# A language tower on eight cores: more of the entry's additions on TensorE, a waiting second tile of gathers, and one engine for the quantisations

## The chip, the cores and the metric

The kernel runs on one Trainium2 chip. Eight cores each compute one of eight sequences, with the same weights and no exchange between them. Cores 0 to 3 form die 0, cores 4 to 7 die 1. The metric is device time in microseconds of the slowest core. Each core has TensorE (PE; its weight loads are shown as PEld), VectorE (DVE), ScalarE (ACT), GpSimd (POOL) and SyncE (SP, which here only issues transfers).

## The reference

For each of 8 sequences of 256 tokens, vocabulary 1024, in float32 unless said otherwise:

```python
# token model: four tables, one per context position (the token and the three before it), and a bias
h = b + sum(Wt[k][x[..., k]] for k in range(4))                    # 256 x 1024 per sequence
# tower on the normalised h: project to 128, four layers, project back to 1024
u = layernorm(h) @ Win.T + bin
for l in range(4):
    y = silu(layernorm(u) * ln1_w + ln1_b)
    u = u + sconv(y, phazor, last_conv) * sc_lin                    # a complex decaying scan over the sequence
    u = u + silu((layernorm(u) * ln2_w + ln2_b) @ W1.T + b1) @ W2.T + b2
h = h + (layernorm(u) * lnl_w + lnl_b) @ Wout.T + bout
# head: a quantised feed-forward on the normalised h, rounded to bf16
xs = bf16(layernorm(h)) * inv_smooth;  scale = max(|xs|) / 127;  q = clip(round(xs / scale))   # for gate and up
inter = bf16(clip(silu((qg @ w_gate.T) * sg * s_wgate) * ((qu @ w_up.T) * su * s_wup), -10, 10))
h = h + (quantised inter @ w_down.T) * si * s_wdown
```

## The kernel before

A core's 256 tokens are two tiles, t = 0 and 1, of 128 tokens, one on each partition. The work has three stages, and each engine runs an order written out by hand; semaphores carry every dependence between engines.

**Entry** (to about 46 us). GpSimd issues eight indirect transfers (`gather(t, k)`, L252), the 128 rows of 4 KB of tile t's context k, tile 0's four and then tile 1's four. VectorE meanwhile builds the scan's rotation table `rot` by doublings (`double_products`, `double_sums`, L831 to L853), each of which waits for the one before by the semaphore `prep_step` (`settled`). It adds contexts 1, 2 and 3 of a tile in SBUF (`add_context`, L862, two additions of 128x1024 for a tile). TensorE puts context 0 and the token bias into PSUM: `first_context` (L465) multiplies the gathered rows by the identity in fp32, `tok_bias` (L458) adds a bias row that was split into three bf16 parts and moved to `bias_rows` by a transfer (`bias_moved`). `embed_sum` (L869) adds both into `h0`. Then come the statistics of `h0` (L875, L885), TensorE's transposes (`embed_turn`, L482), ScalarE's copies (L328), and TensorE's projection to 128 columns (`project`, L491). The layernorm's mean is taken out afterwards with the column sums of Win (`win_total`, L471: eight matmuls with a matrix of -1). VectorE's `tower_input` (L903, L907) makes the tower's input of it. GpSimd computes every reciprocal root (`rstd`, L261), and VectorE makes a diagonal matrix of it (L896), with which TensorE transposes and scales a tile (L510). Filler matmuls, `keep_warm` (L597), stand at four places. The two tiles' first layer is written out instruction by instruction.

**Tower** (46 to 83 us): slots, in each of which one tile is in a convolution phase and the other in an MLP phase. `slot` gives their order on each engine. The change does not touch it.

**Head** (from 83 us), for each tile t and for gate and up (m = 0, 1): ScalarE normalises to `xb` (L392) and copies the residual (L398); VectorE multiplies by the smoothing vector (`smoothed`, L1062 and L1066), takes the absolute maximum (`largest`, L1072), and the scale and its reciprocal (L1077, L1082). `quantise(t, m)` multiplies by the reciprocal and adds a large number that rounds: on ScalarE for (0, 0) and (1, 1) (L404), on VectorE for (0, 1) and (1, 0) (L1088). TensorE transposes the rounded halves (L682), ScalarE copies them as bf16 (L410), and TensorE multiplies with the gate and up weights (L693). VectorE scales the gate (L1093), ScalarE applies silu (L415), VectorE multiplies and makes the inner activation (L1099 to L1132), which is quantised and multiplied with the down weights (L701, L710), scaled and added to the residual (L1137, L1141, GpSimd L307). Fillers, `keep_warm_head` (L602), stand ahead of the head and in the middle of it.

## Time and profile before

| what | us |
|---|---|
| median of 3 runs | 118.5 (118.05 to 118.91) |
| the profiled execution, its own time | 118.48 |
| its span, slowest core (core 3) | 116.4 |
| spans of die 0, cores 0 to 3 | 114.7, 115.6, 116.0, 116.4 |
| spans of die 1, cores 4 to 7 | 112.1, 112.4, 111.8, 112.5 |
| VectorE busy on core 3 | 86.9 (75%) |
| TensorE busy on core 3 | 84.8 (73%) |
| ScalarE, GpSimd busy on core 3 | 34.9 (30%), 31.6 (27%) |

The span is from the first to the last instruction of a core; what lies around it belongs to the time too. The page follows the chain of work that ended last backwards and gives each engine its share.
### The profile page before, as it was taken

The page shows a single profiled execution, that of the slowest core. Times are in us where ns is not written, and L with a number is a line of the kernel's source. Part 1 is how long each engine was busy: PE and PEld are TensorE (multiplying, and loading weights), DVE is VectorE, ACT ScalarE, POOL GpSimd, SP SyncE. Part 2 cuts the span into 40 slices and gives each one's busy share as a digit, 9 for nine tenths or more (in the row PEclk, how much of TensorE's full clock was granted, in tenths as well). Part 3 has the DMA queues.
Part 4 walks back from the last instruction along what each step waited for, and adds up shares of the span by engine and source line. Part 5 has one row for each costly group of instructions (what it writes and reads, how often), then busy time and mean ns, then how long its engine had stood idle before and what let it go on. Part 6 is the DMA issues. An engine that isn't in the chain of part 4 may idle for free.

```text
span 116.4 us, 1536 instructions; the slowest of 8 cores (111.8 to 116.4 us)
## 1 busy us (share of the span) xinstructions
PE 84.8 (73%) x506; PEld 60.3 (52%) x506; DVE 86.9 (75%) x298; ACT 34.9 (30%) x77; POOL 31.6 (27%) x51
## 2 busy tenths in 40 slices
PE   0399951099659679989999999999874647678530
PEld 0398220076349567968877887886522223233200
DVE  5884169999899666767695686736399999888791
ACT  4257000040040201222404031230557920983200
POOL 4778400030301324742331314221205000000440
PEclk9999999859999985999999999999999999999997
DMA  2589998779899894499999960000000000000054
GB/s 32 142 245 313 294 354 305 187 132 284 194 338 151 167 154 120 52 124 172 169 160 141 149 121 3 6 0 0 0 0 0 0 0 0 6 0 3 0 191 170
DMA packets 5768, 14.20 MB, mean 122 GB/s; under 512 B 1536, under 2 KB 1792, under 8 KB 5376
## 3 DMA queue, kind: packets, MB, share of 16 engines
q0 software_dynamic: 1584, 7.34, 29.1%
q1 hardware_dynamic: 3888, 6.72, 23.8%
q10 hardware_dynamic: 288, 0.04, 0.3%
q8 instruction: 4, 0.07, 0.2%
q14 instruction: 4, 0.03, 0.1%
HBM read 16.16 MB, written 1.05 MB: 148 GB/s over the span
## 4 chain that ended last, share of the span: by engine, by line
DVE 48%; PE 34%; issue 5%; another core or an unknown queue 4%; ACT 3%; POOL 2%; DMA 2%; DVEq 0%
PE psum L551 7%; PE psum L564 6%; PE psum L510 5%; PE psum L528 5%; DVE amax L1072 4%; DVE part L862 4%; PE psum L693 3%; DVE mv L885 2%; DVE st_row L880 2%; DVE part L1066 2%; PE psum L505 2%; DVE st_wide L875 2%; POOL rs L261 2%; DVE part L1062 2%
## 5 line engine op out<-in xcount | busy, mean ns | idle before, releaser
L261 POOL TENSOR_TENSOR rs<-mv,half_exp 128x1 f32<-128x1 f32 x22 | 13.4, 617 | 47.0 <-DVE mv L885 47.0
L564 PE MATMUL psum<-w,hid 128*128 128x128 f32 x64 | 9.9, 285 | 0.0
L510 PE MATMUL psum<-rdiag,n 128*128 128x128 f32 x36 | 8.1, 333 | 2.4 <-DVE rdiag L896 2.2
L551 PE MATMUL psum<-z,w 128*128 128x128 f32 x64 | 9.3, 288 | 0.5 <-ACT z L336 0.4
L336 ACT COPY z<-psum 128x128 f32<-128x128 f32 x8 | 2.1, 265 | 22.5 <-PE psum L510 22.5
L564 PEld LDWEIGHTS psum<-w,hid 128*128 128x128 f32 x64 | 8.2, 191 | 1.3 <-ACT hid L341 1.3
L551 PEld LDWEIGHTS psum<-z,w 128*128 128x128 f32 x64 | 7.7, 191 | 2.0 <-ACT z L336 1.9
L252 POOL DMA_INDIRECT part<-in_tok_table,tok_rows x8 | 7.8, 975 | 3.5 <-issue 1.9
L510 PEld LDWEIGHTS psum<-rdiag,n 128*128 128x128 f32 x36 | 5.8, 202 | 4.1 <-DVE rdiag L896 3.4
L307 POOL TENSOR_TENSOR part<-part,h 128x512 f32<-128x512 f32 x2 | 2.5, 1267 | 19.1 <-DVE part L1137 19.1
L482 PE MATMUL psum<-ident,h 128*128 128x128 f32 x16 | 3.2, 354 | 6.0 <-DVE h L869 6.0
L341 ACT ACTIVATE hid<-psum 128x256 f32<-128x256 f32 x16 | 6.1, 383 | 4.6 <-PE psum L551 4.1
L880 DVE BATCH_NORM_STATS2 st_row<-psum 128x6 f32<-128x128 f32 x16 | 4.8, 298 | 3.5 <-PE psum L528 2.3
L611 PE MATMUL psum<-ident,cols 128*128 128x128 f32 x16 | 3.8, 429 | 4.9 <-DMA lnl<-in_lnl 4.9
L265 POOL TENSOR_TENSOR sy<-y,rot 128x128 f32<-128x128 f32 x8 | 4.4, 554 | 9.8 <-ACT y L332 9.8
L920 DVE TENSOR_TENSOR cy<-y,rot 128x128 f32<-128x128 f32 x8 | 2.3, 292 | 6.0 <-ACT y L332 6.0
L482 PEld LDWEIGHTS psum<-ident,h 128*128 128x128 f32 x16 | 2.4, 182 | 7.8 <-DVE h L869 6.2
L505 PE MATMUL psum<-cols,ident 128*128 128x128 f32 x32 | 6.1, 306 | 0.0
L611 PEld LDWEIGHTS psum<-ident,cols 128*128 128x128 f32 x16 | 3.5, 330 | 4.9 <-issue 4.9
L332 ACT ACTIVATE y<-psum 128x128 f32<-128x128 f32 x8 | 2.2, 277 | 12.0 <-PE psum L510 11.5
L896 DVE TENSOR_SCALAR rdiag<-ident,rs 128x128 f32<-128x128 f32 x18 | 5.0, 278 | 0.9 <-POOL rs L261 0.5
L693 PE MATMUL psum<-wg,q_t 128*128 128x512 bf16 x16 | 3.8, 378 | 2.5 <-ACT q_t L410 2.5
(160 smaller groups left out, 206.3 us busy)
## 6 DMA issues: line engine op xcount, KB each, us to landing
w<-in_w SPq DMA_DIRECT2D x8, 256.0 KB, 6.0
wg<-in_wg POOLq DMA_DIRECT2D x1, 1024.0 KB, 10.4
wu<-in_wu POOLq DMA_DIRECT2D x1, 1024.0 KB, 16.6
wd<-in_wd POOLq DMA_DIRECT2D x1, 1024.0 KB, 22.9
...
```

What stands on the lines that cost most here:

```text
L252: g.indirect_dma_start(part[t][k][:, :], None, d["tok_table"].rearrange("k r v -> (k r) v"), bass.IndirectOffsetOnAxis(ap=tok_rows[:, t * ...
L261: g.tensor_tensor(rs[:, t, :], mv[:, t, 1:2], half_exp[:, 0:1], ALU.pow).then_inc(s("ln_rstd", t), 1)
L341: a.activation(hid[:, t, h * 2 * P:(h + 1) * 2 * P], psum[:, BANK_W1 + h, 0:2 * P], ACT.Silu).then_inc(s("hid_done", t), 1)
L482: last = t_.transpose(psum[:, PAIR_EMBED + h, k * P:(k + 1) * P], h0[:, t, b * P:(b + 1) * P], ident[:, :])
L505: t_.matmul(psum[:, bank, 0:P], ident[:, :], bias.to_broadcast([P, P]), start=True, stop=False, skip_group_check=True)
L510: return t_.matmul(psum[:, bank, 0:P], src[:, t, :], rdiag[:, t, :], start=False, stop=True, skip_group_check=True)
L528: last = t_.matmul(residual(t), src[:, t, :], diag[:, l, :], start=False, stop=False, skip_group_check=True)
L551: last = t_.matmul(psum[:, BANK_W1 + k // 2, k % 2 * P:(k % 2 + 1) * P], w1[:, l, k * P:(k + 1) * P], z[:, t, :], start=False, stop=True, ...
L564: last = t_.matmul(residual(t), hid[:, t, k * P:(k + 1) * P], w2[:, l, k, :], start=False, stop=(l == LAYERS - 1 and k == KF - 1), skip_gr ...
L611: last = t_.matmul(psum[:, bank, l * C:(l + 1) * C], src[:, l:l + 1].to_broadcast([P, P]), ident[:, :], start=(l == 0), stop=(l == n - 1), ...
L693: last = t_.matmul(psum[:, (BANK_UP if m else BANK_GATE)[t], :], q_t[m][t][:, k * P:(k + 1) * P], (wu if m else wg)[:, k, :], start=(k == ...
L880: v.bn_stats(st_row[:, t, 0:2, :], src).then_inc(s("ln_stats", t), 1)
```

## The change

At the entry, TensorE adds three contexts of tile 0 (0, 1 and 2) on top of the token bias, which is a single float row now (`tok_row`, loaded by a transfer of ScalarE's queue) times a row of ones; VectorE adds only context 3 together with PSUM. For tile 1 TensorE takes the bias as before and contexts 0 and 1, and VectorE adds contexts 2 and 3 to each other once. Each gather of tile 1 waits on GpSimd until the same one of tile 0 has landed. VectorE folds Win's eight blocks into one (`fold_win`), so that `win_total` is one matmul. The sums of the last doubling move behind tile 0's first norm, and GpSimd's first sine product waits for them (`rot_ready`). The first layer's MLP takes the order of a later slot: tile 1's tower input comes ahead of tile 0's second norm, and `conv_add` of tile 1 between the halves of the down product. The four fillers of the entry go.

In the head, ScalarE quantises all four; VectorE's scaling of tile 0's gate comes behind the last scale and reciprocal; the transposes of (1, 1) come between the two halves of gate product (1, 0); the five fillers in the middle go.

```diff
+            for k in range(ORDER):
+                gather(0, k)
+            for k in range(ORDER):
+                pool.wait_ge(gathered[0][k], 16)
+                gather(1, k)
             rstd(0, LN_EMBED)
             rstd(0, ln_conv(0))
+            pool.wait_ge(s("rot_ready"), 1)
             conv_sine(0, 0)
+            rstd(1, LN_EMBED)
...
+            def tok_float_bias(t):
+                pe.wait_ge(s("ones_ready"), 1)
+                pe.wait_ge(s("loaded_row"), 16)
+                for h in range(2):
+                    t_.matmul(psum[:, PAIR_FIRST[t] + h, :], ones_row[:, :], half(tok_row[:, :], h), start=True,
+                              stop=False, skip_group_check=True)
+            def context(t, k, start=False, stop=False):
+                pe.wait_ge(gathered[t][k], 16)
+                for h in range(2):
+                    last = t_.matmul(psum[:, PAIR_FIRST[t] + h, :], ident[:, :], half(part[t][k][:, :], h),
+                                     start=start, stop=stop, skip_group_check=True)
+                    if stop:
+                        last.then_inc(s("first_done", t), 1)
             def win_total():
-                for k in range(KV):
-                    last = t_.matmul(psum[:, BANK_SUMS, 0:C], minus_ones[:, :], win[:, k, :], start=(k == 0),
-                                     stop=(k == KV - 1))
-                last.then_inc(s("win_summed"), 1)
+                pe.wait_ge(s("folded"), 1)
+                t_.matmul(psum[:, BANK_SUMS, 0:C], minus_ones[:, :], win_folded[:, :], start=True, stop=True)\
+                    .then_inc(s("win_summed"), 1)
...
+            context(0, 0)
+            context(0, 1)
+            context(0, 2, stop=True)
             win_total()
-            for h in range(2):
-                first_context(0, h, start=True)
             pe.wait_ge(s("lnw_copied"), 3)
-            keep_warm(2)
-            pe.wait_ge(s("bias_moved"), 16 * BIAS_PARTS)
-            tok_bias(0, False).then_inc(s("first_done", 0), 1)
-            tok_bias(1, True)
-            keep_warm(1)
             for h in range(2):
                 embed_turn(0, h)
-            first_context(1, 0, stop=True)
+            pe.wait_ge(s("loaded_win"), 32)
             pe.wait_ge(s("sums_copied"), 1)
             project(0)
-            first_context(1, 1, stop=True).then_inc(s("first_done", 1), 1)
+            conv_bias(0, 0)
+            context(1, 0, start=True)
+            conv_turn(0, 0)
             seed(0)
-            conv_bias(0, 0)
-            conv_turn(0, 0)
-            keep_warm(1)
+            tok_bias(1)
+            context(1, 1, stop=True)
...
-            keep_warm_head(5)
             product(1, 0, 0)
+            turn_q(1, 1)
             product(1, 0, 1)
-            turn_q(1, 1)
...
+            def add_contexts(t, k):
+                for n in (k, k + 1):
+                    dve.wait_ge(gathered[t][n], 16)
+                tt(part[t][k + 1][:, :], part[t][k + 1][:, :], part[t][k][:, :], ALU.add).then_inc(s("added", t), 1)
             def embed_sum(t):
-                dve.wait_ge(s("first_done", t), 1)
-                dve.wait_ge(s("added", t), 2)
+                dve.wait_ge(s("added", t), 1) if t else dve.wait_ge(gathered[t][3], 16)
                 for h in range(2):
-                    tt(half(h0[:, t, :], h), half(part[t][1][:, :], h), psum[:, PAIR_FIRST[t] + h, :], ALU.add)\
+                    dve.wait_ge(s("first_done", t), h + 1)
+                    tt(half(h0[:, t, :], h), half(part[t][3][:, :], h), psum[:, PAIR_FIRST[t] + h, :], ALU.add)\
                         .then_inc(s("summed", t), 1)
+            def fold_win():
+                dve.wait_ge(s("loaded_win"), 32)
+                v.tensor_reduce(win_folded[:, :], win[:, :, :].rearrange("p k c -> p c k"), mybir.AxisListType.X,
+                                ALU.add).then_inc(s("folded"), 1)
...
+                    fold_win()
                 double_products(level)
                 double_sums(level)
-            add_context(0, 3)
             embed_sum(0)
             wide_stats(0, 0)
             wide_stats(0, 1)
             aggregate(0, LN_EMBED, 2)
             double_products(DOUBLINGS - 1)
-            double_sums(DOUBLINGS - 1)
-            add_context(1, 2)
             tower_input(0)
             conv_stats(0, 0)
             aggregate(0, ln_conv(0), 1)
             dve.wait_ge(s("lnw_copied"), 3)
             conv_centred(0, 0)
             conv_norm(0, 0)
-            add_context(1, 3)
+            double_sums(DOUBLINGS - 1)
+            settled()
+            dve.sem_inc(s("rot_ready"), 1)
+            add_contexts(1, 2)
             embed_sum(1)
...
             inverse(0, 1)
-            quantise(0, 1)
...
             inverse(1, 0)
-            quantise(1, 0)
             smoothed(1, 1)
             largest(1, 1)
-            gate_scaled(0)
             scale(1, 1)
             inverse(1, 1)
+            gate_scaled(0)
```

Three places show how the instructions move. The first is TensorE from tile 0's projection (`psum<-win,x_t`) to tile 1's transposes, before:

```order
L465 MATMUL psum<-part_0,ident 128x512 [waits gathered_1_0]
L491 MATMUL psum<-win,x_t 128x128 [waits x_copied_0,sums_copied]
L491 MATMUL psum<-win,x_t 128x128 x3
L491 MATMUL psum<-win,x_t 128x128 [waits x_copied_0]
L491 MATMUL psum<-win,x_t 128x128 x3
L465 MATMUL psum<-part_0,ident 128x512 [waits gathered_1_0]
L498 MATMUL psum<-hres,ident 128x128 [waits hres_ready_0]
L505 MATMUL psum<-cols,ident 128x128
L510 MATMUL psum<-rdiag,n 128x128 [waits norm1_done_0]
L597 MATMUL psum<-win,minus_ones 128x512
L482 MATMUL psum<-ident,h 128x128 [waits summed_1,x_copied_0]
```

and with the change (line numbers are those of the changed kernel):

```order
L511 MATMUL psum<-win,x_t 128x128 [waits x_copied_0,sums_copied,loaded_win]
...
L511 MATMUL psum<-win,x_t 128x128 [waits x_copied_0]
...
L525 MATMUL psum<-cols,ident 128x128
L484 MATMUL psum<-part_0,ident 128x512 [waits gathered_1_0]
L484 MATMUL psum<-part_0,ident 128x512
L530 MATMUL psum<-rdiag,n 128x128 [waits norm1_done_0]
L518 MATMUL psum<-hres,ident 128x128 [waits hres_ready_0]
L470 MATMUL psum<-bias_rows,bias_ones 128x512 [waits bias_moved]
L470 MATMUL psum<-bias_rows,bias_ones 128x512
L484 MATMUL psum<-part_1,ident 128x512 [waits gathered_1_1]
L484 MATMUL psum<-part_1,ident 128x512
L502 MATMUL psum<-ident,h 128x128 [waits summed_1,x_copied_0]
```

Both halves of tile 1's context 0 stand behind the projection now, context 1 is new, and tile 1's bias stands between them; the filler is gone.

The second is VectorE from the fourth doubling to the first scan (`cy`), before:

```order
L862 TENSOR_TENSOR part_1<-part_1,part_2 128x1024 [waits gathered_0_2,gathered_0_1]
...
L862 TENSOR_TENSOR part_1<-part_1,part_3 128x1024 [waits gathered_0_3,added_0]
L869 TENSOR_TENSOR h<-part_1,psum 128x512 [waits added_0,first_done_0]
L869 TENSOR_TENSOR h<-part_1,psum 128x512
...
L846 TENSOR_TENSOR rot_tmp<-rot,powers 128x512
...
L862 TENSOR_TENSOR part_1<-part_1,part_2 128x1024 [waits gathered_1_2,gathered_1_1]
L903 SCALAR_TENSOR_TENSOR hres<-win_sums,mv,psum 128x128 [waits ln_aggr_0,sums_copied,projected_0]
...
L896 TENSOR_SCALAR rdiag<-ident,rs 128x128 [waits ln_rstd_0]
L862 TENSOR_TENSOR part_1<-part_1,part_3 128x1024 [waits gathered_1_3,added_1]
L869 TENSOR_TENSOR h<-part_1,psum 128x512 [waits added_1,first_done_1]
L869 TENSOR_TENSOR h<-part_1,psum 128x512
L920 TENSOR_TENSOR cy<-y,rot 128x128 [waits y_done_0,radius_ready,prep_step]
```

and with the change:

```order
L884 TENSOR_REDUCE win_folded<-win 128x128 [waits loaded_win]
...
L879 TENSOR_TENSOR h<-part_3,psum 128x512 [waits first_done_0,gathered_0_3]
L879 TENSOR_TENSOR h<-part_3,psum 128x512 [waits first_done_0]
...
L858 TENSOR_TENSOR rot_tmp<-rot,powers 128x512
L918 SCALAR_TENSOR_TENSOR hres<-win_sums,mv,psum 128x128 [waits ln_aggr_0,sums_copied,projected_0]
...
L911 TENSOR_SCALAR rdiag<-ident,rs 128x128 [waits ln_rstd_0]
...
L849 TENSOR_SCALAR powers<-tiny 128x4
...
L865 TENSOR_TENSOR rot<-rot,rot_tmp 128x4x64
L871 TENSOR_TENSOR part_3<-part_3,part_2 128x1024 [waits prep_step,gathered_1_3,gathered_1_2]
L879 TENSOR_TENSOR h<-part_3,psum 128x512 [waits first_done_1,added_1]
L879 TENSOR_TENSOR h<-part_3,psum 128x512 [waits first_done_1]
L935 TENSOR_TENSOR cy<-y,rot 128x128 [waits y_done_0,radius_ready]
```

The fold takes the place of tile 0's first addition, the second one is gone, and of tile 1's two additions one is left, behind the last doubling's sums and the first diagonal.

The third is ScalarE in the head, from tile 1's `xb` to its last copy ahead of the second silu, before:

```order
L392 ACTIVATE xb<-psum,shift,rs 128x512 [waits shift_done_1]
L392 ACTIVATE xb<-psum,shift,rs 128x512
L398 COPY h<-psum 128x512 x2
L410 ACTIVATE q_t_0<-psum,small 128x512 [waits turned_0] x2
L415 ACTIVATE sl<-gs 128x512 [waits gs_done_0]
L410 ACTIVATE q_t_1<-psum,small 128x512 [waits turned_1] x2
L404 ACTIVATE part_1<-part_1,small,qr 128x1024 [waits rounded_1,qr_done_1]
L410 ACTIVATE q_t_1<-psum,small 128x512 [waits turned_1] x2
L415 ACTIVATE sl<-gs 128x512 [waits gs_done_1]
```

and with the change:

```order
L401 ACTIVATE xb<-psum,shift,rs 128x512 [waits shift_done_1]
L401 ACTIVATE xb<-psum,shift,rs 128x512
L413 ACTIVATE part_1<-part_1,small,qr 128x1024 [waits rounded_0,qr_done_0]
L407 COPY h<-psum 128x512 x2
L419 ACTIVATE q_t_0<-psum,small 128x512 [waits turned_0] x2
L413 ACTIVATE part_0<-part_0,small,qr 128x1024 [waits qr_done_1]
L419 ACTIVATE q_t_1<-psum,small 128x512 [waits turned_1] x2
L424 ACTIVATE sl<-gs 128x512 [waits gs_done_0]
L413 ACTIVATE part_1<-part_1,small,qr 128x1024 [waits rounded_1,qr_done_1]
L419 ACTIVATE q_t_1<-psum,small 128x512 [waits turned_1] x2
L424 ACTIVATE sl<-gs 128x512 [waits gs_done_1]
```

The quantisations `part_1<-part_1` of tile 0 and `part_0<-part_0` of tile 1 are new here, and the silu (`sl`) of tile 0 stands behind tile 1's first `q_t` instead of ahead of it.

## Rows read from the trace of the kernel before

**Rows 1.** The page: its first row, and the chain that ended last by engine.

```profile
span 116.4 us, 1536 instructions; the slowest of 8 cores (111.8 to 116.4 us)
...
DVE 48%; PE 34%; issue 5%; another core or an unknown queue 4%; ACT 3%; POOL 2%; DMA 2%; DVEq 0%
```

**Rows 2.** Spans of the cores: the median of each die.

```profile
die 0 (median of its cores): 115.8 us, clock 0.966
die 1 (median of its cores): 112.3 us, clock 0.971
```

**Rows 3.** Order of time, VectorE, core 3, entry: start, us, what [idle <- releaser].

```profile
12.46 0.16 DVE L836 TENSOR_TENSOR powers<-tiny 128x4 f32<-128x4 f32 x1 [2.35 <-remote]
...
15.41 0.17 DVE L831 TENSOR_TENSOR tiny<-powers 128x8 f32<-128x8 f32 x1 [2.56 <-remote]
...
18.45 1.22 DVE L862 TENSOR_TENSOR part<-part,part 128x1024 f32<-128x1024 f32 x1
...
22.40 1.28 DVE L869 TENSOR_TENSOR h<-part,psum 128x512 f32<-128x512 f32 x2
...
28.43 0.34 DVE L903 SCALAR_TENSOR_TENSOR hres<-win_sums,mv,psum 128x128 f32<-128x128 f32 x1
...
30.38 0.29 DVE L896 TENSOR_SCALAR rdiag<-ident,rs 128x128 f32<-128x128 f32 x1 [0.21 <-POOL rs L261]
...
33.11 0.28 DVE L920 TENSOR_TENSOR cy<-y,rot 128x128 f32<-128x128 f32 x1
```

**Rows 4.** The same for core 4, of the other die.

```profile
14.56 1.23 DVE L862 TENSOR_TENSOR part<-part,part 128x1024 f32<-128x1024 f32 x1 [1.03 <-DMA part<-in_tok_table,tok_rows]
```

**Rows 5.** Order of time, TensorE, core 3, entry.

```profile
10.70 1.88 PE L465 MATMUL psum<-part,ident 128*128 128x512 f32 x4
...
15.91 1.04 PE L458 MATMUL psum<-bias_rows,bias_ones 128*128 128x512 bf16 x4 [1.61 <-DMA bias_rows<-spread_parts]
...
23.14 1.97 PE L482 MATMUL psum<-ident,h 128*128 128x128 f32 x8 [5.34 <-DVE h L869]
24.91 1.57 PE L465 MATMUL psum<-part,ident 128*128 128x512 f32 x2
26.31 1.95 PE L491 MATMUL psum<-win,x_t 128*128 128x128 f32 x16
```

**Rows 6.** Busy time by stretch, core 3: length, engines, granted clock, DMA share, GB/s.

```profile
22.50:26.00 3.50, 2.86 (x10) 2.34 (x11) 3.47 (x9) 1.17 (x2) 0.78 (x1) 0.51 0.76 146
```

**Rows 7.** The gathers' tiles, core 4: issues (ns), and issue to landing (us).

```profile
L252 POOL DMA_INDIRECT part<-in_tok_table,tok_rows x8: 933/936/1203, 3.5 to 12.5; - x8
...
DMA to landing us min/median/max: 6.7/8.6/9.5
```

**Rows 8.** Order of time, VectorE, core 3, head.

```profile
91.17 0.81 DVE L1088 TENSOR_SCALAR part<-part,qr,small 128x1024 f32<-128x1024 f32 x1
...
93.22 1.22 DVE L1072 TENSOR_REDUCE amax<-part 128x1 f32<-128x1024 f32 x1
...
99.42 0.75 DVE L1099 SCALAR_TENSOR_TENSOR uf<-sl,qs,s_u 128x512 f32<-128x512 f32 x1 [0.44 <-ACT sl L415]
...
105.08 0.69 DVE L1105 TENSOR_TENSOR it<-psum,uf 128x512 f32<-128x512 f32 x1 [0.17 <-PE psum L693]
```

**Rows 9.** Order of time, ScalarE, core 3, head.

```profile
87.01 1.24 ACT L404 ACTIVATE part<-part,small,qr 128x1024 f32<-128x1024 f32 x1 [1.44 <-DVE qr L1082]
...
90.30 1.45 ACT L392 ACTIVATE xb<-psum,shift,rs 128x512 bf16<-128x512 f32 x2 [0.30 <-POOL shift L301]
...
92.58 1.29 ACT L410 ACTIVATE q_t<-psum,small 128x512 bf16<-128x512 f16 x2
98.76 0.63 ACT L415 ACTIVATE sl<-gs 128x512 f32<-128x512 f32 x1 [4.88 <-DVE gs L1093]
```

**Rows 10.** Order of time, TensorE, core 3, head.

```profile
97.06 1.24 PE L602 MATMUL psum<-wg 128*128 128x512 bf16 x5
100.11 1.89 PE L693 MATMUL psum<-wg,q_t 128*128 128x512 bf16 x8 [1.81 <-ACT q_t L410]
```

81 lines of the change are left out of this document (31 added, 50 removed).

## The prediction

> **What bounds the kernel now.** I read the page first, then the spans of the cores, then the order of time on each engine of core 3, where the entry (0 to 46 us) and the head (83 to 114 us) are what the change touches. The page says that VectorE carries 48% of the chain that ended last and TensorE 34% [rows 1]. The reader should see a second thing there: 4% is put down to "another core or an unknown queue". The cores view shows what that is worth: die 0 spans 115.8 us, die 1 112.3 us [rows 2], and the mean clocks are alike. On core 3 VectorE stands still twice while it builds the rotation table, 2.35 and 2.56 us, each time for something outside its core [rows 3]; core 4 of die 1 has no such gap, and it reaches its first addition of gathered rows at 14.56 us and waits for the gather itself [rows 4], where core 3 reaches it at 18.45. So the slow die is late by about 4 us at the entry, and its gathers have landed long before VectorE asks for them.
>
> Behind that, VectorE of core 3 works almost without a gap: an addition of two contexts (18.45, 1.22 us; three more like it), a doubling, the sum with PSUM at 22.40, tile 0's tower input at 28.43, the scale diagonal at 30.38, the sum of tile 1, and the first scan from 33.11 [rows 3]. TensorE idles 5.34 us before tile 0's transposes [rows 5], and the granted clock is at 0.51 from 22.5 to 26.0 [rows 6], its lower level of 1.2 GHz, in spite of three filler matmuls (six passes) ahead of that gap. In the head VectorE again has no gap except the waits for ScalarE's silu and one of 0.17 us for TensorE [rows 8].
>
> **The entry, step by step (core 3).** The stall is taken to stay as it is, since the same bytes are loaded and VectorE's work up to the fourth doubling is the same but for a memset of one row.
>
> 1. VectorE before tile 0's sum. Two additions of 1.22 us go; the fold of the Win blocks comes in. No row shows this reduction; the nearest is the absolute maximum over as many elements, 1.22 us [rows 8]. It reads with a stride of one block, so it could cost twice that (one more 1.22, the upper bound); below, nothing, as it reads all 1,024 elements of each partition. I take 1.22. The sum starts at 22.40 - 1.22 = 21.2. TensorE does not hold it: a context is four passes of 128x512, 1.88 us by the row and some 1.7 from start to next start [rows 5], the third context can go at about 14.6 as on core 4 [rows 4], and ends by 16.5. The float bias row (two fp32 matmuls, another 1.7) stands where TensorE waited for its first loads, and pushes the turned norm weights by as much, to about 11; they are asked for after 21.
>
> 2. Tile 0's transposes and projection. Transposes start 0.74 after the sum (22.40 to 23.14) [rows 3, 5], so at 21.9. Before, the projection (26.31, 1.95 us [rows 5]) ended under cover of VectorE's work, 6.03 us from sum to tower input (22.40 to 28.43 [rows 3]). Of it the addition, 1.22, and the sums of the last doubling go elsewhere. I give these sums 0.9, an estimate: the doubling before it, on half the length, took 22.40 - 18.45 - 2 x 1.22 = 1.5 whole. So VectorE is there by 21.2 + 6.0 - 1.2 - 0.9 = 25.1. TensorE's side: 8 transposes take 1.8 us at the low clock (23.14 to 24.91), then the copies (the first ends as the second half is turned), and 16 passes of projection, 1.95 us at the high clock, up to 3.9 at the low [rows 5]. With the clock low until 26.0 as now [rows 6] the projection ends near 26.7; at the high clock it ends at 25.3, at the low throughout 27.2. I take 26.7, for TensorE's gap ahead of it (16.5 to 21.9, one small matmul in it) is no shorter than the one before. Tower input: 28.43 - 26.7 = 1.7 us earlier.
>
> 3. From there to the first scan. Unchanged 2.15 us to the end of the diagonal (28.43 to 30.38 + 0.2) [rows 3]: 28.85. Then what was moved behind it: the sums of the last doubling 0.9, one addition 1.22, two halves of tile 1's sum 1.3: 32.25. TensorE runs beside it, after the diagonal: turn and seed 0.3 each (two passes; 16 are 1.95), tile 1's bias 0.45 (half of 15.91's four passes of 1.04), and context 1, 1.7 [rows 5]: its second half ends at 31.65, VectorE's half sum at 32.35. The later leg decides: 32.35 against 33.11, 0.76 earlier. GpSimd's sine product now waits for the rotation table; ready near 29.8, it costs nothing under VectorE's additions.
>
> 4. Tile 1's gathers wait on GpSimd, and behind them its reciprocal roots, asked for only after tile 0's sum. Eight gathers are issued at even steps from 3.5 to 12.5, so tile 0's last near 7.4; landings take 6.7 to 9.5 us [rows 7]. Tile 1's last is then issued by 17 and lands by 26.5, against an addition that begins at 29.8. SyncE's queue, which waits for tile 1's third and fourth gather before it loads the layers, moves by as much; the first layer's weights are asked for 10 us after. If tile 0's gathers came earlier for it, VectorE of die 0 would not gain: it asks at 18. Cost 0.
>
> 5. The first MLP as a steady slot puts tile 1's tower input ahead of tile 0's norm, and conv_add between the halves of the down product. The same instructions stand in another order; I cost it at 0, within -0.3 and +0.6 (one fp32 projection's wait for the copies).
>
> Entry: -0.75, between -2.0 (high clock throughout, scan at 31.3, and order +0.2) and +0.5.
>
> **The head.** VectorE loses two quantisations of 0.81 [rows 8]; ScalarE gains two, 1.24 each as its own [rows 9]. VectorE's scaling of tile 0's gate then ends 1.3 us earlier, at 97.4 (the last scale and reciprocal, 0.3, now stand ahead of it). ScalarE from 90.30: xb and the copy of h 2.3 (to 92.58), quantise 1.24, copy of q_t 1.3, quantise 1.24, then the transposes and their copy, 0.4 + 1.3 [rows 9]: 98.0 or a little less, where the silu can start; before it started at 98.76. So VectorE's next product starts at 98.5 instead of 99.42, -0.95. For tile 1 the gate is ready on TensorE at 101 instead of 102, the up product near 102.7, before VectorE's call at 104, and the 0.17 that VectorE waited for it at 105.08 [rows 8] goes: -1.1. Bounds: all of 1.6, or none if ScalarE is late by one of its pieces. The reordering of the gate's scaling is in it.
>
> Sum: 118.48 - 0.75 - 1.1 = **116.6 us**. The profiled execution has 118.48, the median of the runs 118.5, so no correction; 2.0 of it lie around the span of 116.4 and stay.
>
> **Rivals.**
> - *The stall shrinks.* It falls in 10 to 15.4 us, while the gathers land, and tile 1's gathers are now asked one by one. For it: the idle time has no owner on the core. Against it: tile 0's four gathers and the bias rows still fill these microseconds. Half of the 4.9 us [rows 3] gone: 116.6 - 2.45 = 114.1. Chance 0.17.
> - *Lower clock in the head.* The five fillers of 1.24 us at 97.06 [rows 10] go, and TensorE has gaps, by the reckoning above, at 95.6 to 96.2 and 98.4 to 99.5. If the clock falls there, three half products (0.95 each, from 1.89 for two [rows 10]) take 2.8 more, the up product ends at 105.4 and not 102.7, 1.5 past VectorE's call: 116.6 + 1.5 = 118.1. Chance 0.27, together with a head that gains nothing because ScalarE is the new bound (117.7) and no faster entry.
> - *Slower: TensorE at the low clock through tile 1's contexts.* The four fillers of the entry are gone, and there are now 3.4 us of contexts between tower input and tile 1's sum, where one half context stood. At the low clock the two contexts take 6.8 instead of 3.4 (a half context took 1.57 us in that stretch, a whole one 1.88 outside [rows 5]), the first ends at 30.4, the second at 35.2, the scan starts near 35.9, 2.8 later than now: 118.48 + 2.8 - 1.1 = 120.2. It decides once the clock stays low beyond 26 + 1.5. Against it: in before the clock was back at 26.0 while TensorE projected, and there it works as densely. Chance 0.10.
>   Beside it stands the Trainium skill, TensorE: Matmul & The Clock Gate, Part 1: the gate follows how busy the array has been of late, which speaks against taking fillers out. By that rule this rival and the one on the head would come together, some 121.7; by the row, fillers did not keep the clock up on core 3 anyway.
> - *The waiting gathers buy nothing.* Already in the sum.
>
> Chances: forecast 0.46 (115.6 to 117.3), stall 0.17, head or entry without gain 0.27, slower 0.10. A comparison of this kernel tells about 1% (1.2 us) from no change. Faster 0.63, same 0.27, slower 0.10. The range reaches from half the stall to the head's lower clock with an entry that gives nothing, 118.9: **114.0 to 118.9**.
>
> **What would show it.** Right: on the slowest core tile 0's PSUM sum starts 1.2 us earlier with VectorE idle times of about 4.9 us ahead of it; the tower input waits for TensorE; the first scan starts 0.5 to 1.5 earlier; from uf of tile 0 the head is 1 us shorter. Wrong: idle times of VectorE "remote" that shrink, grow or move; a fold that takes over 1.5 us; rows of the head with the clock at 0.5; die 1 as the slowest.

## The result, and the profile with the change

The changed kernel takes 113.5 us by the median of its runs (112.4 to 114.4), the kernel before 118.3 on the same chip; the ratio is 0.950, with a 95% interval of 0.941 to 0.959. Two of its four runs had one die at a lower clock; medians here are over all runs, ratios over those without such a die. The profiled execution took 112.41 us with a span of 110.3, against 118.48 and 116.4. The forecast was 116.6, the range 114.0 to 118.9: the sign was right, the size was not.

The page with the change, its first row and its chain by engine, and the die medians of the cores view:

```profile
span 110.3 us, 1505 instructions; the slowest of 8 cores (109.0 to 110.3 us)
...
PE 48%; DVE 30%; ACT 8%; POOL 4%; issue 4%; DMA 3%; ACTq 1%; DVEq 0%
```

```profile
die 0 (median of its cores): 110.2 us, clock 0.970
die 1 (median of its cores): 109.5 us, clock 0.980
```

Against [rows 1] the part of "another core or an unknown queue" is gone, and TensorE has changed places with VectorE. Against [rows 2] die 0 has lost 5.6 us and die 1 2.8: they are level. VectorE of the slowest core, core 2, at the entry, in order of time (start, us, what, idle before):

```profile
13.69 1.90 DVE L884 TENSOR_REDUCE win_folded<-win 128x128 f32<-128x1024 f32 x1
...
17.55 1.47 DVE L879 TENSOR_TENSOR h<-part,psum 128x512 f32<-128x512 f32 x2 [0.48 <-PE psum L484]
...
21.84 0.35 DVE L918 SCALAR_TENSOR_TENSOR hres<-win_sums,mv,psum 128x128 f32<-128x128 f32 x1
...
25.12 1.51 DVE L871 TENSOR_TENSOR part<-part,part 128x1024 f32<-128x1024 f32 x1 [0.21 <-DVE rot L865]
...
27.86 0.28 DVE L935 TENSOR_TENSOR cy<-y,rot 128x128 f32<-128x128 f32 x1
```

TensorE of the same core:

```profile
4.76 3.75 PE L477 MATMUL psum<-tok_row,ones_row 1*128 1x512 f32 x4 [4.76 <-DMA tok_row<-in_rows]
8.44 3.78 PE L627 MATMUL psum<-ident,cols 128*128 128x128 f32 x16
...
12.45 5.85 PE L484 MATMUL psum<-part,ident 128*128 128x512 f32 x12
...
33.96 0.79 PE L530 MATMUL psum<-rdiag,n 128*128 128x128 f32 x2 [1.94 <-DVE rdiag L911]
...
35.39 1.91 PE L571 MATMUL psum<-z,w 128*128 128x128 f32 x8
```

The two stalls of 2.35 and 2.56 us [rows 3] have no counterpart, on this core or any other. Laid side by side, core 3 before and core 2 with the change, the time goes like this:

| stretch | before | changed | difference |
|---|---|---|---|
| start to tile 0's sum | 22.40 | 17.55 | -4.85 |
| to the first scan | 10.71 | 10.31 | -0.40 |
| first scan to third (start at 46.14, 41.27) | 13.03 | 13.41 | +0.38 |
| third scan to tile 1's `xb` | 44.16 | 44.18 | 0 |
| from there to VectorE's last row (113.14, 107.17) | 22.84 | 21.72 | -1.12 |

The first line is the question: it is as large as the stall (2.35 + 2.56 us) that the forecast left in place, and the forecast had -1.2 for it from VectorE's work.

### The profile page after: what moved, and what is told of

The parts are those of the page before. It is cut to its first block, busy times and chain, and to the rows that moved or that the text cites. A ratio compares the mean times of both kernels' runs of the same rounds, so it can differ in the third digit from the quotient of the medians.

```text
span 110.3 us, 1505 instructions; the slowest of 8 cores (109.0 to 110.3 us)
## 1 busy us (share of the span) xinstructions
PE 86.9 (79%) x487; PEld 59.9 (54%) x493; DVE 84.0 (76%) x295; ACT 37.5 (34%) x79; POOL 31.6 (29%) x51
## 4 chain that ended last, share of the span: by engine, by line
PE 48%; DVE 30%; ACT 8%; POOL 4%; issue 4%; DMA 3%; ACTq 1%; DVEq 0%
PE psum L571 9%; PE psum L584 7%; PE psum L530 6%; PE psum L484 5%; PE psum L548 4%; PE psum L627 4%; PE psum L477 3%; POOL rs L265 3%; DMA tok_row<-in_rows 3%; DVE st_row L895 2%; DVE mv L900 2%; ACT part L413 2%; PE psum L671 2%; DVE n L905 2%; ACT q_t L419 2%
## 5 line engine op out<-in xcount | busy, mean ns | idle before, releaser
L265 POOL TENSOR_TENSOR rs<-mv,half_exp 128x1 f32<-128x1 f32 x22 | 13.4, 618 | 37.6 <-DVE mv L900 37.6
L571 PE MATMUL psum<-z,w 128*128 128x128 f32 x64 | 10.0, 304 | 0.4 <-ACT z L343 0.4
L484 PE MATMUL psum<-part,ident 128*128 128x512 f32 x20 | 9.6, 621 | 0.0
L571 PEld LDWEIGHTS psum<-z,w 128*128 128x128 f32 x64 | 8.6, 209 | 1.6 <-ACT z L343 1.5
L477 PE MATMUL psum<-tok_row,ones_row 1*128 1x512 f32 x4 | 3.7, 1089 | 4.8 <-DMA tok_row<-in_rows 4.8
L484 PEld LDWEIGHTS psum<-part,ident 128*128 128x128 f32 x20 | 4.0, 210 | 3.8 <-issue 3.6
L695 PE MATMUL psum<-ident_half,part 128*128 128x128 f16 x32 | 2.7, 234 | 3.7 <-ACT part L413 3.7
L419 ACT ACTIVATE q_t<-psum,small 128x512 bf16<-128x512 f16 x8 | 5.1, 690 | 1.5 <-PE psum L695 1.5
L706 PE MATMUL psum<-wg,q_t 128*128 128x512 bf16 x15 | 5.0, 477 | 0.6 <-ACT q_t L419 0.6
L525 PE MATMUL psum<-cols,ident 128*128 128x128 f32 x32 | 5.5, 288 | 0.0
```

The lines of the kernel that those rows point to most:

```text
L265: g.tensor_tensor(rs[:, t, :], mv[:, t, 1:2], half_exp[:, 0:1], ALU.pow).then_inc(s("ln_rstd", t), 1)
L419: a.activation(half(q_t[m][t][:, :], h), halves((PAIR_U if m else PAIR_G) + h), ACT.Identity, bias=minus_offset).then_inc(s("copied", t), 1)
L477: t_.matmul(psum[:, PAIR_FIRST[t] + h, :], ones_row[:, :], half(tok_row[:, :], h), start=True, stop=False, skip_group_check=True)
L484: last = t_.matmul(psum[:, PAIR_FIRST[t] + h, :], ident[:, :], half(part[t][k][:, :], h), start=start, stop=stop, skip_group_check=True)
L525: t_.matmul(psum[:, bank, 0:P], ident[:, :], bias.to_broadcast([P, P]), start=True, stop=False, skip_group_check=True)
L571: last = t_.matmul(psum[:, BANK_W1 + k // 2, k % 2 * P:(k % 2 + 1) * P], w1[:, l, k * P:(k + 1) * P], z[:, t, :], start=False, stop=True, ...
```

## The experiments

They ran on several chips, each beside the kernel before on the same chip, and each ratio is to that kernel.

### What takes the stall away

**1. The waits alone**, in the kernel before; **2. the changed kernel without them.**

```diff
-            for t in TILE:
-                for k in range(ORDER):
-                    gather(t, k)
+            for k in range(ORDER):
+                gather(0, k)
+            for k in range(ORDER):
+                pool.wait_ge(gathered[0][k], 16)
+                gather(1, k)
```

> The kernel before with one thing of the change alone: GpSimd issues tile 1's gather k only once tile 0's gather k has landed. Theory A (the standing idle times of VectorE and ScalarE on die 0 in 10 to 15.4 us come from tile 1's four gathers, queued right behind tile 0's and issued in 8.6 to 13.2 us, and go when these are spread): VectorE of die 0 has no idle time without an owner on its core in 9 to 16 us, the first scan of the slowest core starts 3.5 to 4.5 us earlier than at 33.1, and the time is 114 to 115.2, ratio 0.96 to 0.975. Theory B (the stall goes for another reason: TensorE's early wait for the bias rows, the work on VectorE, a different order of loads): idle times of 3 to 5 us stay on die 0, the time is 118 to 118.8, ratio 1.00. Theory C (the waits cost something in the old order, where VectorE adds tile 1's third context before tile 0's tower input, at 27): up to 1 us on top of either.

Measured: 114.7 us against 118.4, ratio 0.966 (0.958 to 0.974). All cores are within 111.9 to 112.7 us of span. No core shows an idle time of VectorE over 0.2 us in 9 to 18 us without an owner; what stands there is a wait for the gather, on core 4, the slowest:

```profile
15.34 1.23 DVE L864 TENSOR_TENSOR part<-part,part 128x1024 f32<-128x1024 f32 x1 [1.71 <-DMA part<-in_tok_table,tok_rows]
```

Theory A holds in its cause and time; the first scan of that core starts at 30.00, though, 3.1 us earlier and not 3.5 to 4.5, since part of the time won goes into this wait. C does not hold: VectorE waits for no gather at the addition at 27.

> The changed kernel without the waits of tile 1's gathers on tile 0's: GpSimd issues all eight one behind the other, as before. Theory A (back-to-back gathers make the stall): VectorE and ScalarE of die 0 stand idle again for 2.5 to 5 us in 10 to 16 us, and the time is 115 to 117.5 (ratio to the kernel before 0.975 to 0.99); where less than the whole stall comes back it is because VectorE has 0.5 to 1 us of waiting for TensorE there already. Theory B (other parts of the change took the stall away): no such idle times, the time stays at 112.4 to 113.5, ratio 0.95.

Measured: 119.5 us by the median (117.9 to 121.0), above the kernel before; it has no ratio, as die 1 is the longer one in all six runs. The stall is back, 3.75 to 4.95 us on each of the four cores of die 1 and nothing on die 0 (the kernel before had it on die 1 of this chip as well). VectorE, core 7, of the run of 117.9:

```profile
13.10 0.17 DVE L847 TENSOR_TENSOR powers<-tiny 128x4 f32<-128x4 f32 x1 [1.83 <-remote]
...
15.33 0.17 DVE L842 TENSOR_TENSOR tiny<-powers 128x8 f32<-128x8 f32 x1 [1.84 <-remote]
...
27.15 0.35 DVE L917 SCALAR_TENSOR_TENSOR hres<-win_sums,mv,psum 128x128 f32<-128x128 f32 x1 [1.48 <-PE psum L510]
```

It came out above both forecasts, on this core, for one more reason: behind the stall TensorE has stood still (3.22 us ahead of its small product, 1.38 ahead of the transposes), and its projection takes 2.79 us instead of 2.02, so that VectorE waits once more. The two experiments settle the cause: the waits remove the stall, and nothing else in the change does.

**3. How many gathers must be open.** The same kernel before, with the waits set otherwise. One wait for tile 0's fourth gather ahead of all of tile 1's (at most four open):

```diff
-            for t in TILE:
-                for k in range(ORDER):
-                    gather(t, k)
+            for k in range(ORDER):
+                gather(0, k)
+            pool.wait_ge(gathered[0][ORDER - 1], 16)
+            for k in range(ORDER):
+                gather(1, k)
```

> The kernel before, with one wait: GpSimd issues tile 1's four gathers one behind the other, but only once tile 0's fourth has landed. Theory A1 (what stalls VectorE and ScalarE of a die is that more than four gathers are open at once): no stall anywhere, since no more than four are open; the first addition of tile 1 (at 27) still finds its data, time 114 to 115.5, ratio 0.96 to 0.975, as with the waits one by one. Theory A2 (it is the fifth to eighth gather being issued back to back, however many are open): the stall comes back 5 us later, behind 15 us, 2 to 5 us of it on one die, time 116.5 to 119.

Measured: no stall on any core, though tile 1's four are issued back to back from 16 us on, so A2 falls. But the time is 118.5, ratio 1.001 (0.997 to 1.006): tile 1's third gather now lands too late for the addition ahead of tile 0's tower input, by 0.8 to 3.0 us on the eight cores (VectorE, core 3):

```profile
26.69 1.22 DVE L864 TENSOR_TENSOR part<-part,part 128x1024 f32<-128x1024 f32 x1 [2.89 <-DMA part<-in_tok_table,tok_rows]
```

`gather(1, k)` behind tile 0's gather k - 2 (up to six open), here as the diff, and behind k - 1 (five; the same with `k >= 1` and `k - 1`):

```diff
-            for t in TILE:
-                for k in range(ORDER):
-                    gather(t, k)
+            for k in range(ORDER):
+                gather(0, k)
+            for k in range(ORDER):
+                if k >= 2:
+                    pool.wait_ge(gathered[0][k - 2], 16)
+                gather(1, k)
```

> The kernel before, with up to six gathers open: tile 1's first two are issued at once, its third once tile 0's first has landed, its fourth once tile 0's second has. Theory A1 (a stall lasts while more than four gathers are open): six are open from 10 to 11 us on, and about two more gathers have to land before the number is down to four, so a die still stalls, by 2 to 4 us instead of 4 to 5: 115.5 to 118, ratio 0.975 to 0.995. Theory A2 (back-to-back issue): the third and fourth are spread to 9.5 and 11, close to the unhindered 11 and 12.2, so the whole stall stays: 118 to 118.8. A third possibility (the limit lies above six): no stall, 114 to 115.2.

> The kernel before, with at most five gathers open: tile 1's first is issued at once, each further one once tile 0's of the number before has landed. Theory A1 in its sharp form (any gather above four open stalls the die): 1 to 3 us of stall between 9 and 16 us on one die, 115.5 to 117.5. Theory A3 (the ring of open gathers has to be fuller than that, six or more, and the stall grows with how many of the die's cores have it so): no stall, 114.2 to 115.3, as with the waits one by one.

Measured: six, 117.9 us, ratio 0.995 (0.990 to 1.000); five, 115.8, ratio 0.983 (0.978 to 0.987). VectorE, core 1 with six, and core 5 with five:

```profile
12.38 0.16 DVE L839 TENSOR_TENSOR powers<-tiny 128x4 f32<-128x4 f32 x1 [2.30 <-issue]
...
15.30 0.17 DVE L834 TENSOR_TENSOR tiny<-powers 128x8 f32<-128x8 f32 x1 [2.53 <-remote]
```

```profile
11.61 0.16 DVE L839 TENSOR_TENSOR powers<-tiny 128x4 f32<-128x4 f32 x1 [1.62 <-remote]
```

With six, the four cores of one die lose 2.4 to 4.8 us each; with five, the four cores of one die lose 0.4, 1.0, 2.0 and 2.7; with four, none in these kernels. It is not always nothing with four: below, two cores of experiment 6 lose 0.8 and 1.2, one core of experiment 13 loses 0.6, and four of experiment 11, where a load of 512 KB goes out behind the first gather, 0.3 to 0.9. The loss grows with the number open. It is not the same core by core: in the run with six, core 7 issued its eight as densely as core 1 and lost nothing, so the cores of a die seem to matter together. What exactly is held up was not settled. The rows show a VectorE that waits for its own last result, and ScalarE stands still as well, in the kernel before on core 3 until 15.58, for sums that TensorE, which went on with its matmuls, had ended by 10.9:

```profile
8.89 1.97 PE L471 MATMUL psum<-win,minus_ones 128*128 128x128 f32 x16
...
15.58 0.27 ACT L374 COPY win_sums<-psum 128x128 f32<-128x128 f32 x1 [4.73 <-remote]
```

### The head, and the sum of the parts

**4. The head's part alone** in the kernel before (two quantisations on ScalarE, no five fillers, the gate's scaling last). ScalarE's part of the edit:

```diff
+            quantise(0, 1)
             copy_h1(1)
             copy_turned(0, 1)
+            quantise(1, 0)
+            copy_turned(1, 0)
             gate_silu(0)
-            copy_turned(1, 0)
```

> The kernel before with the head's part of the change alone: ScalarE also quantises tile 0's second and tile 1's first product, the five filler matmuls among the products go, the gate's scaling stands behind the last scale. The sum of the prediction gives -1.1 us: 117.2 to 117.5, ratio 0.988 to 0.993, with the stalls of die 0 as before. Rival (the gain seen in the head of the changed kernel depends on where the entry puts the cores, or the clock of TensorE falls in the head without the fillers): no gain, 118.1 to 118.8, ratio 0.997 to 1.003.

Measured: 117.5 against 118.4, ratio 0.987 (0.981 to 0.992). From tile 1's `xb` (91.11 on core 7) VectorE's last row starts 21.71 us later, where it was 22.84: the forecast of -1.1 to a tenth. With the stall in place, the head's gain is the whole difference.

**5. The changed kernel again, 6. waits and head on the old entry.**

> The changed kernel as it is, on the same chip as the next three, as the measure for them: 112.2 to 113 in executions without a lower clock on a whole die, ratio 0.945 to 0.955. If the stall were a matter of the chip or of the execution, and not of the gathers, it would show here in some execution.

> The kernel before with the waits of tile 1's gathers and the head's part of the change, and the old entry otherwise. If the parts add up (waits alone 118.42 to 114.7, head alone about -1.0): 113.5 to 113.9; what then remains to the changed kernel, 0.6 to 1.5 us, is what the rest of the entry is worth. Rival (the entry's other parts give nothing once the stall is gone): 112.3 to 112.9, as the changed kernel.

Measured: 113.2 (ratio 0.959, 0.956 to 0.963) and 114.8 (0.969, 0.962 to 0.976, resting on single times from 113.4 to 115.0). The parts don't quite add up. The head's stretch is 21.7 to 22.0 us on all cores there too; the loss is ahead of it. VectorE of the old entry asks for tile 0's third gather at 13.5 to 15.0 and waits for it up to 2.2 us, so tile 0's sum starts anywhere from 17.95 to 20.87 by core (18.2 to 19.3 in experiment 1). Core 5, the last:

```profile
16.91 1.23 DVE L865 TENSOR_TENSOR part<-part,part 128x1024 f32<-128x1024 f32 x1 [2.14 <-DMA part<-in_tok_table,tok_rows]
```

In the changed kernel it asks for gathered rows only behind the rotation table, and the sum starts at 16.8 to 18.3. What the rest of the entry is worth is the difference of the ratios, 1.1 us (0.0095 of 118.5) beside experiment 5, whose interval just overlaps, and 2.2 us by the changed kernel's first ratio of 0.950. As I read the rows, it is less a shorter sum of work than one that does not hang on the landing of a gather; no run separates the two.

### What TensorE's order at the entry is worth

**7. bf16 bias and the sums of the Win blocks on TensorE**, as before; **8. the turns of the norm weights between tile 0's second and third context.** (A turn here is a matmul that lays a column of weights out as rows in PSUM.) TensorE's order in experiment 7, which also has the eight matmuls of `win_total` back and no `fold_win`:

```diff
-            tok_float_bias(0)
...
-            context(0, 0)
+            context(0, 0, start=True)
             context(0, 1)
+            pe.wait_ge(s("loaded_win"), 32)
+            win_total()
+            tok_bias(0)
             context(0, 2, stop=True)
-            win_total()
```

> The changed kernel, but tile 0's token bias as the bf16 rows of before (between its second and third context, no separate load of an fp32 row) and the Win blocks summed by TensorE as before (no fold on VectorE). Theory D (the fp32 bias rows, 3.75 us on TensorE from 4.76, and VectorE's fold, 1.90 us at 13.69, are what tile 0's sum waits for; the bf16 rows cost half a microsecond): tile 0's sum starts 0.7 to 1.5 us earlier than at 17.55, the time is 111.4 to 112.2, 0.5 to 1 us under the changed kernel. Rival (the landing of tile 0's last gather, or the bias rows' own transfers, set the sum's start, so that TensorE only waits for something else): no gain, or up to 0.7 us more.

> The changed kernel with TensorE's turns of the norm weights put between tile 0's second and third context, where they stood ahead of the first. Theory D2 (TensorE, not VectorE or the gathers, is what tile 0's sum waits for by 0.3 to 1 us: float bias 3.75, turns 3.8, contexts 5.85 us, one behind the other without a gap from 4.76 to 18.3): the first context starts at about 9.5 instead of 12.5, the turns run while the third gather is on its way, the sum starts 0.3 to 0.9 us earlier without a wait for TensorE, the time is 0.3 to 0.8 us lower: 111.8 to 112.3. Rival (with gaps ahead of the contexts TensorE's clock is lower there, or the copies of the turned weights now hold the transposes): no gain, or 0.5 to 1 us more.

TensorE's order in experiment 8:

```diff
+            context(0, 0)
+            context(0, 1)
             for bank, src, _, n in weight_groups:
                 ...
-            context(0, 0)
-            context(0, 1)
             context(0, 2, stop=True)
```

Both were to save time, and both lost: 115.4 us (lowest 114.3 and 114.8), and 116.7 (ratio 0.984, 0.979 to 0.989). In experiment 7 tile 0's sum starts at 17.4 to 20.0, where 0.7 to 1.5 us less than 17.55 was expected, and VectorE waits up to 2.74 us for TensorE, which has the Win sums (1.95 us from 13.98 on core 3) and a wait for the bias rows' transfer (0.84) ahead of its third context. VectorE, core 3:

```profile
18.35 1.47 DVE L879 TENSOR_TENSOR h<-part,psum 128x512 f32<-128x512 f32 x2 [2.74 <-PE psum L482]
```

TensorE, core 6 of experiment 8:

```profile
5.25 3.75 PE L477 MATMUL psum<-tok_row,ones_row 1*128 1x512 f32 x4 [5.25 <-DMA tok_row<-in_rows]
13.19 6.29 PE L484 MATMUL psum<-part,ident 128*128 128x512 f32 x8 [4.20 <-DMA part<-in_tok_table,tok_rows]
19.32 1.95 PE L629 MATMUL psum<-ident,cols 128*128 128x128 f32 x16
```

Tile 0's first gather lands between 10.9 and 12.0 us on the other cores, here at 13.2, not at about 9.5 as I had it. With the turns out of the way TensorE only waits for it, and then its eight passes take 6.29 us where dense ones take 3.8 (twelve take 5.85 in the changed kernel). Two runs take that apart. **9. The turns twice**, once in the gap and once between the contexts; **10. no bias row at all**, so that tile 0's embedding lacks its constant.

> As the kernel with the turns of the norm weights between tile 0's second and third context (8 passes of contexts took 5.2 to 6.6 us there behind a gap of 2.1 to 4.3 us, ratio 0.984), but the turns are done twice: once ahead of the first context, where they fill the gap, and once between. Theory F (the loss was the granted clock at its lower level after the gap): 8 passes of contexts take 3.8 us, the turns between 1.95, tile 0's sum starts at 18.5 to 19.5 instead of 20.3 to 22.5, the time is 113.6 to 114.8, although TensorE has 3.8 us more work. Rival (the loss was the turns' place, behind which the copies and the third context stand): no better than 115.4 to 117.7, or worse.

> The changed kernel without tile 0's token bias (the two fp32 bias rows and the load of their row are left out, so tile 0's embedding lacks a constant). Theory F (the float bias costs nothing on the path: it fills TensorE's wait for the first gather and its activity brings the clock up for the contexts): turns end at 8.7, a gap of 2 us, contexts partly at the lower clock; tile 0's sum starts no earlier than now, 17 to 18.5 by core, the time is 112.8 to 114.5. Theory D (the bias rows' 3.75 us delay the contexts): the contexts start at the landing, 10.3 to 11.9 instead of 11.0 to 13.2, the sum starts 0.5 us earlier on average, the time is 112.2 to 112.8.

TensorE, core 6 of experiment 9, then core 0 of experiment 10:

```profile
8.75 3.78 PE L627 MATMUL psum<-ident,cols 128*128 128x128 f32 x16
...
12.75 4.34 PE L484 MATMUL psum<-part,ident 128*128 128x512 f32 x8
```

```profile
4.70 3.70 PE L624 MATMUL psum<-ident,cols 128*128 128x128 f32 x16 [4.70 <-DMA lnl<-in_lnl]
...
11.12 7.11 PE L482 MATMUL psum<-part,ident 128*128 128x512 f32 x12 [2.50 <-DMA part<-in_tok_table,tok_rows]
```

The turns done twice are 115.9 us (ratio 0.975, 0.966 to 0.983), 1.1 us under once by the ratios, with 3.8 us more work; the intervals overlap, so the time alone doesn't show it. The rows do: the eight passes take 3.6 to 4.3 us on all cores (5.2 to 6.6 before), and the sum starts at 18.2 to 20.1, not at 19.1 to 22.5. Theory F had the sum at 18.5 to 19.5 and the time 1 us too low. Without the bias row the contexts take 7.11 us for 5.85 on core 0, the sum starts at 16.8 to 17.6 (16.8 to 18.3 with it), and the time is 114.8 (ratio 0.970, 0.956 to 0.984): cores 0 and 1 then take 7.26 us from third to fourth scan, where it is 5.70 on the others, at a mean clock of 0.93 and 0.95. So the 3.75 us of the bias row cost the path little: they fill TensorE's wait for the first gather, and on most cores what they would free goes into gaps and slower contexts. They do not bring the speed up themselves: on all eight cores of the changed kernel the turns right behind them still take 3.5 to 3.8 us, as they do without them. Why the clock then fell again in the slots is not shown. The Trainium skill, TensorE: Matmul & The Clock Gate, Part 1, has the throttled state as the default, which activity releases. The trace agrees in durations (the same 16 turns take 3.70 us from 4.70 and 1.95 from 19.32, a factor of two, as between 1.2 and 2.4 GHz), but the bias row's 3.75 us released nothing.

**11. The Win blocks' 512 KB loaded behind tile 0's first gather, 12. the same with 8 and 13.**

```diff
+            sp.wait_ge(gathered[0][0], 16)
+            sp.dma_start(win[:, :, :], d["win"]).then_inc(s("loaded_win"), 16)
```

> The changed kernel with the 512 KB of the Win blocks loaded only once tile 0's first gather has landed (SyncE waits for it). Theory G (the Win blocks compete with tile 0's first gather, which lands 10.3 to 11.9 us although it is issued at 3.3 to 3.7): the first gather lands 1 to 2 us earlier, at 9 to 10, the contexts still wait for the turns until 12.2, so the sum gains at most 0.5; if the Win blocks land by 14, the time is 112.2 to 113. Rival (they arrive later than VectorE's fold at 13.7 asks for them): 1 to 3 us of wait for them on VectorE, 113.5 to 116.

> The late load of the Win blocks together with the turns between the second and third context and the first MLP in the order of before. If theory G holds and the first gather lands by 9.5, right behind the float bias rows (they end at 8.5), the gap is under 1 us, TensorE's clock rises, and the sum starts at 16.3 to 16.8: 111.5 to 112.3, faster than the changed kernel. If the gather still lands behind 10.5, or the Win blocks come late: 114 to 117.

Measured: 120.4 us (ratio 1.015, 1.006 to 1.024) and 118.6 (1.003). Half of theory G holds: in experiment 11 the first gather is there by 8.2 to 8.8 us on all cores (SyncE's load goes out on it), where in the changed kernel GpSimd has it at 10.4 to 11.9, so the blocks do compete with it. But now they come behind three open gathers and beside the next. SyncE's queue and VectorE, core 6:

```profile
8.76 0.33 SPq L232 DMA_DIRECT2D win<-in_win  x1
```

```profile
19.36 1.87 DVE L885 TENSOR_REDUCE win_folded<-win 128x128 f32<-128x1024 f32 x1 [5.89 <-DMA win<-in_win]
```

### The first MLP

**13. The first MLP in the order of before**, on all engines, in the changed kernel; it was measured twice, the second time beside experiment 5. VectorE's part of the edit:

```diff
             conv_scan(0, 0)
+            mlp_stats(0, 0)
+            mlp_centred(0, 0)
             wide_stats(1, 0)
+            mlp_norm(0, 0)
             wide_stats(1, 1)
             aggregate(1, LN_EMBED, 2)
             tower_input(1)
-            mlp_stats(0, 0)
-            mlp_centred(0, 0)
             conv_stats(1, 0)
             aggregate(1, ln_conv(0), 1)
-            mlp_norm(0, 0)
```

> The changed kernel with its step 5 undone: the first MLP in the order of before on all engines (VectorE: tile 0's norm among tile 1's wide statistics; TensorE: conv_add before tile 1's projection, both down products before tile 1's conv_add; ScalarE: hidden before silu; GpSimd: root of tile 0's MLP norm first). Theory E (the new order gives back part of the entry's gain: from the first scan to the third it takes 12.8 to 13.7 us where before it took 12.35, since VectorE waits 1.05 to 1.97 us for the down product instead of 0.16): 12.3 to 12.5 us again, the time 0.4 to 1.2 us under the changed kernel's 112.4 to 112.8, so 111.4 to 112.2. Rival (the loss belongs to the granted clock, which is at its lower level there on some cores in either order, or the old order waits elsewhere because the rotation table and the roots now come at other times): same as the changed kernel, 112.4 to 113.2.

> The changed kernel with the first MLP in the order of before, once more, now beside the changed kernel itself. Theory E (from first scan to third 12.35 us instead of 12.8 to 13.7): 0.4 to 0.9 us under the changed kernel of this call. Rival (another core, with a later first gather or a lower clock, then sets the time, as it may have in its first comparison, where it came out at 112.71 by the median): within 0.3 us of it.

Measured: 112.7 (ratio 0.953, 0.937 to 0.969), then 112.8 against 113.2 (0.957, 0.952 to 0.961, against 0.959). By the times alone that is no shown difference. The trace shows one: from first to third scan 12.36 us on six cores of experiment 13 (second time) and 12.98 on two, against 12.78 on five and 13.4 to 13.5 on three in experiment 5. The longer value of each pair goes with a lower granted clock. Stretches 32 to 36 and 36 to 40 us of experiment 5, cores 2 and 3 (length, PE busy, weight loads, DVE, ACT, POOL, granted clock, DMA share, GB/s):

```profile
32.00:36.00 4.00, 2.06 (x14) 1.76 (x12) 2.65 (x11) 0.27 (x1) 1.64 (x3) 0.87 0.88 231
36.00:40.00 4.00, 4.00 (x30) 3.92 (x29) 1.91 (x6) 1.04 (x3) 0.56 (x1) 0.70 0.89 192
...
32.00:36.00 4.00, 2.59 (x19) 2.21 (x19) 2.73 (x11) 1.31 (x4) 1.65 (x3) 1.00 1.02 227
36.00:40.00 4.00, 2.91 (x23) 2.32 (x21) 2.48 (x11) 0.28 (x1) 1.06 (x2) 1.00 0.95 345
```

The changed kernel's rows ahead of the experiments show it too: shortly behind a gap of 1.94 us, eight passes of 128x128 take 1.91 us at 35.39. On core 1 of experiment 14, with fillers in that gap, the same eight take 1.06.

**14. Fillers in TensorE's gap** of 1.94 us ahead of tile 0's first MLP turn, in the changed kernel (1.4 us of them); **15. one filler of 0.5 us** ahead of tile 1's `conv_add`, with the old order of 13. The edit of 14:

```diff
+            keep_warm_entry(BANK_TURN3, 4)
+            keep_warm_entry(BANK_TURN3, 2)
             norm_bias(BANK_TURN3, ln2_b[:, 0:1])
```

> The changed kernel with two filler matmuls (three passes' worth, 1.4 us at the higher clock) in TensorE's gap of 1.94 us ahead of tile 0's first MLP turn, at 32 to 34 us. Theory H (the gap lowers the granted clock from 33 to 39 us on some cores, always on the slowest, where the second scan's successor then comes 0.3 to 1 us later): second scan to third takes 5.06 us on all cores instead of 5.06 to 6.03, the time is 0.4 to 0.8 us under the changed kernel's 113.2: 112.3 to 112.8. Rival (the clock falls whatever stands in the gap, as all cores work at once): no change, 113 to 113.5, or 0.3 more where the fillers run late.

> The changed kernel with the first MLP in the order of before and one filler (half a bank, 0.5 us) in the gap of 0.84 us ahead of tile 1's convolution sum. By theory H the 0.6 us that its slowest core loses between second and third scan (4.7 instead of 4.09) goes: 112.1 to 112.6 against 112.8 without the filler. Rival: the gap of 0.84 us matters little, 112.6 to 113.

Measured: 113.2 us (ratio 0.954, 0.943 to 0.964) and 112.5 (0.951, 0.944 to 0.958). In both traces every core has the shorter value, 12.78 and 12.36 us, and the granted clock 1.00 from 32 to 44 us (without fillers 5 of 16 cores were lower in the two traces of the changed kernel, and 3 of 16 in those of experiment 13); core 1, the slowest, of experiment 14:

```profile
32.00:36.00 4.00, 3.28 (x20) 2.37 (x19) 2.56 (x10) 0.43 (x2) 1.64 (x3) 1.00 0.91 310
36.00:40.00 4.00, 3.31 (x28) 2.72 (x26) 2.70 (x10) 0.88 (x3) 1.11 (x3) 1.00 0.99 314
```

So theory H holds for the mechanism. By the time, experiment 14 shows no gain over the changed kernel; 15 has the lowest median of all, 0.7 us under the changed kernel's of experiment 5, with intervals that just overlap, but its ratio of 0.951 is no lower than the changed kernel's first, 0.950. Whether it is faster is open.

## Why the prediction came out as it did

**The stall "is taken to stay as it is": wrong, and nearly the whole miss.** The reason given was that the same bytes are loaded and VectorE does the same work. That looked at what is moved, not at when it is asked for; the one thing the change did to it, the waits on GpSimd, stood in step 4 and was costed at 0 because nobody waits for those gathers. They were a cost to others while they were open. Experiment 1 puts 3.7 us on this step by the medians, 4.1 by the ratio, and experiment 2 shows that nothing else in the change takes the stall away. Of the 5.25 us that the first scan gained, 4.91 are the stall; the rest of the entry gave 0.34, not 0.75. The rival named the right cause ("tile 1's gathers are now asked one by one") but had half of it go, at 0.17, because tile 0's four gathers still fill the stretch; four open at once do little or no harm. Two of the prediction's signs of being wrong came: VectorE's idle times "remote" shrank, and the fold took over 1.5 us.

**Step 1** (the sum 1.2 us earlier). Apart from the stall the sum came no earlier at all: 4.85 us against a stall of 4.91. Two terms were too small: the fold took 1.90 us, not 1.22, within the bounds given; the float bias took 3.75, not 1.7, since it runs first and at half the speed, 0.94 us a pass where the contexts' passes, from which I had the rate, take 0.47. "TensorE does not hold it" missed by 0.48 us on the slowest core. The third context did not end by 16.5 but at 18.3, because bias and turns hold TensorE until 12.45.

**Step 2** (tower input at the end of TensorE's leg, with the clock low). Wrong in its cause: contexts right up to the transposes kept TensorE dense, the projection took 2.02 us, and VectorE did not wait for it. From sum to tower input it took 4.29 us; the step had 5.5 (21.2 to 26.7).

**Step 3.** Forecast 5.65 us from tower input to first scan, measured 6.02 (21.84 to 27.86). VectorE's leg decided, not TensorE's, and the one addition took 1.51 us in place of 1.22. GpSimd's sine product runs from 25.09 to 25.55 beside it, and so on all eight cores, where the addition takes 1.50 or 1.51. The Trainium skill, GPSIMD Engine Reference, Specifications, says that GpSimd shares its SBUF interfaces with VectorE, with contention where VectorE's instruction has two SBUF inputs; the 0.29 us agree with it.

**Step 4.** Its issue times hold (the last gather issued at 16.70 against "by 17"); its cost of 0 was the miss above.

**Step 5** (order at 0, within -0.3 and +0.6). Measured, on the slowest cores, +0.38 us from first to third scan; at the full clock 12.78 against 12.36, +0.42, plus 0.6 to 1.0 where the clock falls. A loss was priced at nothing; the bounds held on core 2, not on core 0 (13.74).

**The head.** Forecast for `uf` of tile 0 -0.95 and for the end -1.1; measured 9.12 to 8.14 us behind tile 1's `xb`, -0.98, and -1.12 at the end. The pieces were right too: VectorE waits 0.92 us for the silu and no longer for TensorE.

```profile
93.59 0.75 DVE L1107 SCALAR_TENSOR_TENSOR uf<-sl,qs,s_u 128x512 f32<-128x512 f32 x1 [0.92 <-ACT sl L424]
...
99.12 0.69 DVE L1113 TENSOR_TENSOR it<-psum,uf 128x512 f32<-128x512 f32 x1
```

**The other rivals.** A lower clock in the head costs nothing here: the half products it would slow, 1.03 us for four passes at 91.80 and 95.20, run at full speed without the five fillers (only the first eight passes, at 84.72, took 3.13 us in place of 1.89, and VectorE did not wait for them). The slower case, TensorE at its lower level through tile 1's contexts, did not come, nor did the two together: the two contexts take 1.88 us each. Its mechanism did, elsewhere: passes slowed behind a gap in experiments 2, 8 and 10.
